# Graph network on one Trainium2 core: where VectorE adds a pair's gathered rows within its step of the first layer

## The chip, the cores and the metric

The kernel runs on one core of a Trainium2 chip. The metric is the device time of one execution in microseconds, as the median of several runs. The core's engines have a queue of instructions each: TensorE (PE in the profile; its weight loads are PEld), VectorE (DVE), ScalarE (ACT), GpSimd (POOL) and SyncE (SP). They run side by side and wait for each other through semaphores.

## The reference: what is computed

Two layers of a graph network over 6250 nodes of 128 features and 100,000 edges, the edges in ascending order of `dst`. Everything is fp32.

```python
def layer0(h, edge_index, edge_feat):
    msg_input = concatenate([h[src], h[dst], edge_feat], axis=-1)      # 128 + 128 + 16
    messages = silu(msg_input @ W1 + b1) @ W2 + b2
    agg = segment_sum(messages, dst, num_segments=6250)
    h_new = silu(concatenate([h, agg], axis=-1) @ W3 + b3) @ W4 + b4
    return h_new + h

def layer1(h, edge_index):
    z = (1.0 + eps) * h + segment_sum(h[src], dst, num_segments=6250)
    r = relu(z @ V1 + c1) @ V2 + c2 + h
    return relu(layernorm(r) * gamma + beta)

x = layernorm(x + layer0(x, (src, dst), edge_attr_16))
x = layernorm(x + layer1(x, (src, dst)))
```

The change lies in the first layer. `W1` is split by its rows there: the source's term `x @ W1[0:128] + b1` of every node is stored in DRAM as `src_term`, from which the rows of the edges' sources are gathered; the destination's and the edge features' terms come from matrix products.

## The kernel before, in words

**Pairs.** The edges are cut into 196 groups of 512, and two groups make a *pair*; there are 98 pairs. Since the edges are in order of `dst`, a pair's destinations lie within a window of 128 nodes. For each pair `k`:

- SyncE loads its destinations and edge features (`load_pair`, lines 719 and 733).
- GpSimd gathers the sources' rows of `src_term`: `gather_rows`, line 874, one indirect DMA for each 128 edges, eight for a pair, into a ring of eight slots `gath` (a slot holds a group's 512 rows of the four chunks). The gathers of pair `k` therefore wait until VectorE has read the rows of pair `k - 4`; each half waits on `rows_added` of its own.
- VectorE makes the one-hots that spread the window's terms over the edges (`windows`, line 1925) and those that sum the messages by destination (`one_hots`, line 1653).
- TensorE turns the edge features (`turn_ef`, lines 1202 and 1204) and forms the pre-activations without the source's term in `bank[0]` and `bank[1]` (`pre_sums`, lines 1234 and 1238, signal `pre_ps`). It starts on a bank when VectorE has read the pair before out of it (`rows_added`).
- VectorE adds the gathered rows: `add_rows`, line 1940, two instructions, from `bank[h]` and `gath` to `msg`, signal `rows_added` after each. For the first two pairs (`FROM_X`) it copies only.
- ScalarE applies SiLU to `msg` (`messages`, line 1024).
- TensorE sums the messages by destination into `bank[2]` or `bank[3]` (`message_sums`, 16 products of line 1254, then the degrees, line 1257, whose end signals `sums_ps`).
- VectorE adds that to the kept sums `S` and to the degrees `T` (`add_sums`, lines 1949, 1950 and 1953, signal `sums_added`).

**Beside the pairs.** Finished blocks of nodes ("units", every second step) go through the update and the layer norm: `hidden0`, `out0` and `turn_x1` on TensorE, `rows0` (line 2067 and on) and `ordered_norm0` on VectorE, `store0` and others on ScalarE. In steps 1 to 44 VectorE also sorts the edges by source for the second layer (`sort_edges`, compare and exchange in three instructions a stage, lines 1740 to 1748), with TensorE's transposes of the keys. In later steps the second layer's neighbour sums are begun ("early octets"): `load_early` on SyncE, `early_hots` on VectorE (lines 2002 and 2008), `early_rows` (line 1388) and `early_sums` (line 1401) on TensorE, `keep_early` (line 1069) on ScalarE, `add_early` on VectorE. The second layer follows, from about 1585 us to the end.

**The order of the work.** Each engine runs one loop of steps, and `steps` writes the order of a step out by hand: a list of stages, each with a lag. `of_pair(2, body)` calls `body` in step `s` for pair `s - 2`; the stages of a step are issued in the order of the list. VectorE's list (lines 2183 to 2187) is, for step `s`: unit rows, `add_early`, `windows` of pair `s - 1`, `one_hots` of pair `s - 2`, `ordered_norm0`, `add_sums` of pair `s - 3`, `sort_edges`, `early_hots`, and last `add_rows` of pair `s - 2`. TensorE's (lines 1518 to 1524) is: `early_kept`, `turn_ef` of pair `s - 1`, `pre_sums` of pair `s - 2`, `early_sums`, `early_rows`, `keys_taken`, `message_sums` of pair `s - 3`, `turn_x1`, `out0`, `hidden0`, `turn_keys`. ScalarE's (lines 1123 to 1127): the units' parts, `edge_features` of pair `s - 1` (line 1011), `window_x` (line 1003), `degrees` (line 1017), the first half of `messages` of pair `s - 2`, `keep_early`, the second half.

What the two adds wait for:

```python
def add_rows(k, m, q):
    dve.wait_ge(sums_ps, done(k - 2))              # msg of pair k - 2 has been summed
    ...
        dve.wait_ge(pre_ps, done(2 * k + h))
        ...
        dve.wait_ge(gathered[slot], 16 * CH * (q + 1))

def add_sums(k, m, q):
    ...
    dve.wait_ge(sums_ps, done(k))
    dve.wait_ge(sums_added, done(k - 1))
```

Of the kernel before, what the change touches and what calls it, by code (L numbers as in the profile page):

```python
# [57 lines left out]
def build(nc, x, src, dst, ef, W1, b1, W2, b2, W3, b3, W4, b4, eps, V1, c1, V2, c2, gamma, beta, out):  # L58
    N, E = x.shape[0], src.shape[0]
    NG = -(-E // GE)  # L60
    NPAIR = NG // 2
# [33 lines left out]
    with ExitStack() as ctx:  # L95
# [322 lines left out]
        def of_pair(lag, body):  # L418

            return lag, NPAIR, body  # L420

        def of_unit(lag, body):

            def at_even(i, m, q):
                if m % 2 == 0:
                    body(i // 2 if isinstance(i, int) else q * 2 + m // 2)
            return lag, 2 * UNITS, at_even

        def of_early(lag, body):

            return lag + FIRST_EARLY, EARLY, body
# [22 lines left out]
        def of_tiles(lag, body):  # L454

            return lag, {step: (n, first, count, n % 2) for n, (step, first, count, _, _) in enumerate(TILES1)}, body
# [98 lines left out]
        def either_order(eng, ordered, any_order):  # L555

            eng.wait_ge(order_known, 1)
            misfit = eng.value_load(misfit_count[0:1, 0:1], min_val=0, max_val=P * NPAIR + 3 * E)
            with eng.If(misfit > 0):
                eng.wait_ge(x1_out, landed(NT - 1))  # L560
                any_order()
            with eng.Else():
                ordered()
# [64 lines left out]
        def of_unit_in(first, last, lag, body):  # L628

            count, _, part = last - first, None, of_unit(0, lambda j: body(first + j))[2]  # L630
            return lag + 2 * first, 2 * count, part
# [16 lines left out]
        TURNS = (21, 22, 24, 25, 28, 29, 31, 32, 35, 36, 40, 41)  # L648
        TILES1 = tile_order()
        ENDS = [first + count for _, first, count, _, _ in TILES1].index(NT)  # L650

        def row(a):
# [875 lines left out]
        def _(dve):  # L1528
# [119 lines left out]
            def one_hots(first, read, made):  # L1648
                def body(k, m, q):
                    u = m % 2  # L1650
                    dve.wait_ge(read, done(k - 2))
                    shape = [P, 2 * CH, PW]
                    ve_.tensor_tensor(oh[:, u, :, :], iota_ps.unsqueeze(1).to_broadcast(shape),  # L1653
                                      dst_rel[:, ds((k + first) * (2 * CH), 2 * CH)].unsqueeze(2).to_broadcast(shape),
                                      ALU.is_equal).then_inc(made, 1)
                return body
# [515 lines left out]
            def any_order():  # L2172
# [10 lines left out]
            steps(dve, NPAIR - 2, range(1, SORTED + 2), at_steps({  # L2183
                5: weight_products, **{k + 2: lambda k=k: keep_from_x(k) for k in range(FROM_X)}}), *in_banks(9, rows0),
                  of_early(4, add_early), of_pair(1, windows), of_pair(2, one_hots(0, sums_ps, oh_made)),
                  of_unit(9, ordered_norm0), of_pair(3, add_sums), (0, NPAIR, sort_edges),
                  of_early(1, early_hots), of_pair(2, add_rows))
            either_order(dve, ordered1, any_order)


# [22 lines left out]
```

## Time and profile before

| what | value |
|---|---|
| median of 3 runs | 2191.78 us (2186.53 to 2193.09) |
| the profiled execution's own time | 2188.38 us |
| its span | 2186.6 us |
| mean granted TensorE clock | 0.773 |
| TensorE busy | 1421.2 us (65%) |
| TensorE's weight loads busy | 1166.2 us (53%) |
| GpSimd busy | 1105.7 us (51%) |
| VectorE busy | 975.1 us (45%) |
| ScalarE busy | 526.8 us (24%) |
| DMA | 214.15 MB, mean 98 GB/s |

The span is the time from the first to the last instruction of the profiled execution, its own time is what the metric gives for that same execution, and the median is over the unprofiled runs. Busy shares are means over both layers. In the rows further down, a row of a timeline has the start in us, the busy time, the engine, the line of the code, the operation, what it writes and reads, the shape and the count of instructions joined in the row; the bracket is the idle time ahead of it on that engine and what ended it ("issue" is nothing that the profile shows, "remote" a signal whose sender it can't name).

### The profile page before, as it was taken

The numbers are of one execution on the slowest core, as the hardware profiler recorded it, in microseconds if no ns is written. First come the engines' busy times: TensorE is split into PE (matmuls) and PEld (weight loads), VectorE is DVE, ScalarE is ACT, GpSimd is POOL, SyncE is SP. The second block draws the span as 40 slices with busy tenths as digits, with TensorE's granted clock in tenths as the row PEclk, the third lists the DMA queues.
The fourth block names the chain that finished last, engine by engine and source line by source line (L and its number), as shares of the span: only waits on it lengthen the run. The fifth ranks groups of instructions, "written<-read, shape, count | busy, mean of one in ns | idle before, by whom it ended". The sixth has DMA issues, their size and how long they took to land.

```text
span 2186.6 us, 31275 instructions
## 1 busy us (share of the span) xinstructions
PE 1421.2 (65%) x8173; PEld 1166.2 (53%) x8173; DVE 975.1 (45%) x2212; ACT 526.8 (24%) x1159; POOL 1105.7 (51%) x1161
## 2 busy tenths in 40 slices
PE   4654455554555556676666767676548888888884
PEld 4444344444445445454554545455437777777773
DVE  4345444343433333334343333333334656666565
ACT  2312222222223323233232333223301111111111
POOL 4554444444455555454554545455355656566660
PEclk8776667777677777676777777777669999999996
DMA  5321122222222423333232333332146555556640
GB/s 170 78 60 51 51 57 58 55 61 56 53 65 65 84 75 88 85 85 90 78 91 78 92 84 86 87 82 78 33 135 198 173 174 178 180 170 178 183 144 27
DMA packets 189124, 214.15 MB, mean 98 GB/s; under 512 B 60426, under 2 KB 149517, under 8 KB 189011
## 3 DMA queue, kind: packets, MB, share of 16 engines
q1 hardware_dynamic: 138399, 131.62, 19.9%
q0 software_dynamic: 36352, 74.52, 14.2%
q10 hardware_dynamic: 14260, 6.68, 1.1%
q8 instruction: 49, 0.80, 0.2%
q14 instruction: 64, 0.52, 0.1%
HBM read 202.74 MB, written 9.85 MB: 97 GB/s over the span
## 4 chain that ended last, share of the span: by engine, by line
another core or an unknown queue 35%; PE 22%; issue 19%; DVE 14%; DVEq 4%; ACT 3%; SPq 1%; DMA 1%; ACTq 1%; POOLq 0%; POOL 0%
PE bank L1254 5%; PE bank L1234 4%; PE bank L1238 3%; DVEq L1944 3%; DVE msg L1940 2%; PE bank L1401 2%; PE bank L1388 2%; PE bank L1439 2%; DVE bank L1740 1%; ACT S L1077 1%; DVE oh L1653 1%; DVE src_rows_f L1744 1%; PE bank L1257 1%; DVE src_rows_f L1748 1%
## 5 line engine op out<-in xcount | busy, mean ns | idle before, releaser
L874 POOL DMA_INDIRECT gath<-src_term,src_col x768 | 742.0, 966 | 743.6 <-DVE msg L1940 521.4
L1234 PE MATMUL bank<-terms 64*128 64x512 f32 x392 | 226.2, 1126 | 337.7 <-DVE msg L1940 333.3
L874 POOL DMA_INDIRECT gath<-layer_input,src_col x336 | 326.5, 972 | 221.1 <-PE bank L1367 123.2
L1949 DVE TENSOR_TENSOR S<-S,bank 128x128 f32 x98 | 28.3, 289 | 776.1 <-remote 439.8
L1024 ACT ACTIVATE msg<-msg 128x512 f32<-128x512 f32 x196 | 122.1, 631 | 963.3 <-DVE msg L1940 934.2
L1254 PE MATMUL bank<-oh,msg 128*128 128x128 f32 x1568 | 234.8, 297 | 65.8 <-issue 64.5
L1234 PEld LDWEIGHTS bank<-terms 64*128 64x128 f32 x392 | 72.2, 307 | 361.3 <-issue 283.7
L1238 PEld LDWEIGHTS bank<-terms 64*128 64x128 f32 x1568 | 222.2, 318 | 61.9 <-issue 61.6
L1254 PEld LDWEIGHTS bank<-oh,msg 128*128 128x128 f32 x1568 | 210.0, 208 | 82.7 <-issue 80.8
L1439 PE MATMUL bank<-S 128*128 128x288 f32 x672 | 192.5, 444 | 35.1 <-ACT S L1077 30.3
L1238 PE MATMUL bank<-terms 64*128 64x128 f32 x1568 | 201.4, 399 | 0.0
L1439 PEld LDWEIGHTS bank<-S 128*128 128x128 f32 x672 | 137.9, 211 | 81.2 <-issue 41.3
L1653 DVE TENSOR_TENSOR oh<-bank,dst_rel 128x1024 f32<-128x1024 f32 x140 | 170.6, 1218 | 0.0
L1202 PE MATMUL bank<-ident,ef_s 128*128 128x128 f32 x98 | 37.6, 384 | 180.7 <-ACT As L1069 127.1
L1367 PE MATMUL bank<-oh,gath 128*128 128x128 f32 x672 | 103.8, 289 | 58.0 <-issue 56.3
L1077 ACT COPY S<-bank 128x512 f32<-128x512 f32 x84 | 46.1, 588 | 391.7 <-remote 349.7
L2008 DVE TENSOR_TENSOR S<-bank,dst_of 128x2304 f32<-128x2304 f32 x44 | 112.3, 2555 | 55.5 <-PE bank L1439 24.2
L1367 PEld LDWEIGHTS bank<-oh,gath 128*128 128x128 f32 x672 | 89.8, 200 | 65.3 <-issue 64.7
L1940 DVE TENSOR_TENSOR msg<-bank,gath 128x512 f32<-128x512 f32 x192 | 123.0, 682 | 0.9 <-DVE dst_rows_f L1748 0.5
L1202 PEld LDWEIGHTS bank<-ident,ef_s 128*128 128x128 f32 x98 | 16.0, 163 | 195.3 <-issue 150.3
L2002 DVE TENSOR_SCALAR xT<-xT,even_odd 128x1024 f32<-128x1024 f32 x84 | 60.9, 766 | 23.5 <-remote 22.9
L1925 DVE TENSOR_SCALAR terms<-dst_bc,node_col 128x512 f32<-128x512 int32 x98 | 67.0, 684 | 7.0 <-issue 7.0
(221 smaller groups left out, 1950.0 us busy)
## 6 DMA issues: line engine op xcount, KB each, us to landing
dst_bc<-in_dst SPq DMA_DIRECT2D x195, 128.0 KB
xT<-sorted_src SPq DMA_DIRECT2D x42, 512.0 KB
xs<-layer_input SPq DMA_DIRECT2D x136, 128.0 KB
gath<-src_term,src_col POOLq DMA_INDIRECT x768
terms<-layer_input SPq DMA_DIRECT2D x88, 128.0 KB
near_b<-layer_input SPq DMA_DIRECT2D x88, 128.0 KB
msg<-layer_input SPq DMA_DIRECT2D x80, 128.0 KB
ef_s<-in_edge_attr SPq DMA_DIRECT2D x97, 64.0 KB
```

Source lines behind the costliest of these rows:

```text
L874: g.indirect_dma_start(out=to[:, j * D:(j + 1) * D], out_offset=None, in_=table[0:rows, :], in_offset=bass.IndirectOffsetOnAxis(ap=indices ...
L1024: a.activation(of, of, ACT.Silu).then_inc(msg_made, 1)
L1077: a.copy(rows_kept[:, h, :], bank[h][:, :]).then_inc(rows_kept_made, 1)
L1234: mm(bank[h][:, :], ef_b[own[h], u, 0:P], wef_of[own[h], :], start=True, stop=False)
L1238: made = mm(bank[h][:, j * D:(j + 1) * D], dst_is[own[h], u, j, :], ef_b[own[h], u, P:2 * P], start=False, stop=last)
L1254: mm(bank[2 + u][:, 0:PW], msg[:, 2 * u + c // CH, c % CH * D:(c % CH + 1) * D], oh[:, u, c, :], start=c == 0, stop=c == 2 * CH - 1)
L1367: last = mm(bank[2 + u][:, 0:PW], gath[:, s, c % CH * D:(c % CH + 1) * D], oh[:, u, c, :], start=c == 0, stop=c == 2 * CH - 1)
L1439: last = mm(bank[4][:, 0:DW], rows_kept[:, c // CH, c % CH * D:(c % CH + 1) * D], dst_hot[:, u, c, :], start=o % LATE == 0 and c == 0, sto ...
L1653: ve_.tensor_tensor(oh[:, u, :, :], iota_ps.unsqueeze(1).to_broadcast(shape), dst_rel[:, ds((k + first) * (2 * CH), 2 * CH)].unsqueeze(2). ...
L1925: ve_.tensor_scalar(dst_is[:, u, :, :], dst_bc[:, u, :].rearrange("n (p j) -> n j p", j=CH), node_col[:, ds(k, 1)], None, ALU.is_equal).th ...
L1940: ve_.tensor_tensor(to, bank[h][:, :], gath[:, slot, :], ALU.add).then_inc(rows_added, 1)
L2008: ve_.tensor_tensor(hot, iota1_ps.unsqueeze(1).to_broadcast(shape), dst_of[:, ds(first, count)].unsqueeze(2).to_broadcast(shape), ALU.is_e ...
```

## The change

In VectorE's list of stages `of_pair(2, add_rows)` moves from the last place to the place behind `one_hots`, ahead of `ordered_norm0`, `add_sums`, `sort_edges` and `early_hots`. Nothing else changes.

```diff
--- before.py
+++ after.py
@@ -2183,8 +2183,8 @@
             steps(dve, NPAIR - 2, range(1, SORTED + 2), at_steps({
                 5: weight_products, **{k + 2: lambda k=k: keep_from_x(k) for k in range(FROM_X)}}), *in_banks(9, rows0),
                   of_early(4, add_early), of_pair(1, windows), of_pair(2, one_hots(0, sums_ps, oh_made)),
-                  of_unit(9, ordered_norm0), of_pair(3, add_sums), (0, NPAIR, sort_edges),
-                  of_early(1, early_hots), of_pair(2, add_rows))
+                  of_pair(2, add_rows), of_unit(9, ordered_norm0), of_pair(3, add_sums), (0, NPAIR, sort_edges),
+                  of_early(1, early_hots))
             either_order(dve, ordered1, any_order)
```

## Rows read from the trace of the kernel before

**Rows 1.** The page's chain of waits that ended last, by engine.
```profile
another core or an unknown queue 35%; PE 22%; issue 19%; DVE 14%; DVEq 4%; ACT 3%; SPq 1%; DMA 1%; ACTq 1%; POOLq 0%; POOL 0%
```

**Rows 2.** List of waits, whole span: total us, times, longest us.
```profile
POOL gath L874 <- DVE msg L1940: 525.5, 93, 9.2
DVE S L1949 <- remote: 439.8, 54, 10.0
...
PE bank L1234 <- DVE msg L1940: 333.3, 45, 11.6
```

**Rows 3.** Windows, line 1949 alone: us, VectorE busy (count), clock, DMA share, GB/s.
```profile
117.00:1560.00 1443.00, 26.86 (x93) 0.72 0.28 72
131.00:787.00 656.00, 11.85 (x41) 0.71 0.24 59
879.00:1492.00 613.00, 11.55 (x40) 0.72 0.32 86
```

**Rows 4.** Timeline, two steps of the sorting stage, 505 to 546 us.
```profile
511.28 0.29 DVE L1949 TENSOR_TENSOR S<-S,bank 128x128 f32 x1 [6.66 <-remote]
...
512.52 1.29 DVE L1940 TENSOR_TENSOR msg<-bank,gath 128x512 f32<-128x512 f32 x2
...
513.36 2.58 PE L1234 MATMUL bank<-terms 64*128 64x512 f32 x4 [5.01 <-DVE msg L1940]
513.49 1.05 POOL L874 DMA_INDIRECT gath<-src_term,src_col  x1 [4.47 <-DVE msg L1940]
...
514.32 1.22 DVE L1653 TENSOR_TENSOR oh<-bank,dst_rel 128x1024 f32<-128x1024 f32 x1
...
519.56 0.38 PE L1257 MATMUL bank<-ident,deg_col 128*1 128x128 f32 x2
...
522.41 0.96 POOL L874 DMA_INDIRECT gath<-src_term,src_col  x1 [0.31 <-issue]
525.20 0.29 DVE L1949 TENSOR_TENSOR S<-S,bank 128x128 f32 x1 [9.66 <-remote]
...
531.55 1.29 DVE L1940 TENSOR_TENSOR msg<-bank,gath 128x512 f32<-128x512 f32 x2 [0.25 <-DVE dst_rows_f L1748]
...
544.50 0.29 DVE L1949 TENSOR_TENSOR S<-S,bank 128x128 f32 x1 [6.68 <-remote]
```

**Rows 5.** Timeline, one step of the later stage, 1018 to 1035 us.
```profile
1018.37 0.96 POOL L874 DMA_INDIRECT gath<-src_term,src_col  x1 [4.99 <-DVE msg L1940]
...
1019.37 0.29 DVE L2067 SCALAR_TENSOR_TENSOR v<-xt,b_bc 128x128 f32<-128x128 f32 x1 [0.68 <-DMA xt<-in_x]
...
1020.86 0.69 DVE L1925 TENSOR_SCALAR terms<-dst_bc,node_col 128x512 f32<-128x512 int32 x1 [0.26 <-issue]
...
1027.20 0.95 POOL L874 DMA_INDIRECT gath<-src_term,src_col  x1 [0.30 <-issue]
...
1029.16 0.27 PE L1254 MATMUL bank<-oh,msg 128*128 128x128 f32 x1 [1.78 <-issue]
...
1030.60 0.58 PE L1257 MATMUL bank<-ident,deg_col 128*1 128x128 f32 x2
...
1031.38 0.29 DVE L1949 TENSOR_TENSOR S<-S,bank 128x128 f32 x1 [6.39 <-PE bank L1257]
...
1033.32 1.28 DVE L1940 TENSOR_TENSOR msg<-bank,gath 128x512 f32<-128x512 f32 x2
```

**Rows 6.** Timeline, the first layer's last steps, 1545 to 1568 us.
```profile
1545.59 2.58 PE L1234 MATMUL bank<-terms 64*128 64x512 f32 x4 [3.23 <-issue]
...
1554.64 0.96 POOL L874 DMA_INDIRECT gath<-layer_input,bridge_rows  x1 [0.31 <-issue]
...
1559.40 0.29 DVE L1949 TENSOR_TENSOR S<-S,bank 128x128 f32 x1 [11.63 <-PE bank L1257]
...
1560.91 2.58 PE L1234 MATMUL bank<-terms 64*128 64x512 f32 x4 [0.87 <-DVE msg L1940]
...
1567.81 0.29 DVE L1949 TENSOR_TENSOR S<-S,bank 128x128 f32 x1 [2.59 <-PE bank L1257]
```

## The prediction

> **What bounds the kernel now.** I read the page's chain of waits first: the largest share of the chain that ended last, 35%, is time that the profile can't name, ahead of TensorE's 22% and VectorE's 14% [rows 1]. No engine is simply full, so the list of waits comes next. Three of its waits meet at one place: TensorE's line 1234 (pre-activations) waits 333.3 us for VectorE's line 1940, the add of the gathered rows; GpSimd's gathers wait 525.5 us for the same line; and VectorE stands 439.8 us ahead of line 1949, the add of a pair's sums, for something unnamed [rows 2]. Then the period of a step, from the count of line 1949: 93 steps in 1443 us between 117 and 1560 us, 15.5 us each; in the sorting stage 41 in 656 us (16.0), in the later stage with early octets 40 in 613 us (15.3) [rows 3].
>
> What one step is made of stands in the timeline. In two steps of the sorting stage [rows 4] VectorE's sums' add comes at 511.28, 525.20 and 544.50, its rows' add at 512.52 and 531.55. The first step sorts next to nothing (1.24 us from sums' add to rows' add), the second sorts at length (6.35 us); from rows' add to the next sums' add they take 12.68 and 12.95 us. So the whole difference of the periods, 13.9 against 19.3 us, is what VectorE does between its two adds. After the rows' add, TensorE's pre-activations start (513.36) and GpSimd's eight gathers for the pair four ahead (513.49), a train below. TensorE's last message product is on record at 519.56, yet the sums' add, which waits for that product alone, starts at 525.20: not when TensorE's record ends but 1.83 us after the last gather's (522.41 + 0.96). The later stage is alike [rows 5]: a train from 1018.37 to 1028.15, message products with gaps of up to 1.78 us until 1030.60, the sums' add at 1031.38.
>
> The trace holds a test of this [rows 6]. Where two trains join (the last gather ends at 1554.64 + 0.96 = 1555.60), pre-activations that start at 1545.59 are followed by the sums' add at 1559.40, 13.8 us later. One step on there is no gather, and the same work takes from 1560.91 to 1567.81, 6.9 us. I read it so: while a train runs, most of TensorE's signals reach the others only after its end. The loop is: rows' add, train, release, sums' add, sorting or early one-hots, rows' add.
>
> **What the change does to it.** No instruction is added or removed. Two adds per pair move ahead of normalisation, sums' add, sorting and early one-hots of the same step. They issue no DMA. Their waits are for sums two pairs old, for gathers issued four pairs ago, and for the pre-activations of their own pair, which TensorE makes ahead of the message products of the same step. GpSimd's gathers follow the adds as before. SyncE's loads follow windows, early one-hots and TensorE, each a step ahead of its use.
>
> Queued behind the adds, 1.3 us later (two adds in one row of 1.29 us [rows 4]), are now: normalisation, read by a store and by a transpose of the next step; the sums' add, of which TensorE's message products want the one two pairs back; the sort, read in the next step; the early one-hots, read by the next step's early products. Each has a step of slack as cover, so I price these at nothing; without it they cost 1.3 us in 93 steps, 121 us.
>
> What goes: at the release the pre-activations' signal is there no later than the sums', so VectorE does the rows' add at once. The stretch from rows' add to the next release stays; that from sums' add to rows' add leaves the loop and lies beside the train. In the sorting stage it is the period less the stretch that stays, 16.0 - 12.8 (mean of 12.68 and 12.95) = 3.2 us, in 41 steps 131 us. In the later stage it is 1033.32 - 1031.38 = 1.94 us [rows 5], in 40 steps 78 us. For the 12 other steps of the 93 I take 1.75, between 1.24 and the mean of the sorting stage: 21 us. Sum: 230 us.
>
> Does it fit beside a train? The longest that VectorE has to do there is the 6.35 us, the rows' add 1.29, windows and one-hots 1.73 (from 513.81, the end of the rows' add, to 515.54) and a unit's rows 1.49 (1019.37 to 1020.86 [rows 5]): 10.9 of 12.7 us. It fits; what is longer would come back in full.
>
> Sorting ran beside an idle GpSimd and will run beside gathers; the trace has no row for that pair. Below, nothing excludes a cost of zero and nothing suggests a gain; above, all of the 2.0 us of sorting in a mean step (3.2 less the 1.24 of a step that sorts next to nothing) lengthens the train, 80 us in 41 steps. Nearest rows: the gather beside the windows takes 1.05 us, the last of the train, with VectorE idle, 0.96 [rows 4]. I take that 0.1 us per step, 4 us, and leave it in the rounding. Here the Trainium skill speaks against the change ("GPSIMD Engine Reference", Key points): GpSimd shares its SBUF interfaces with VectorE, and contends with VectorE's instructions in a two-port mode or with two SBUF inputs. By that rule the upper bound would hold and the sum would be 230 - 80 = 150 us; the 0.1 us of the row agrees with it in sign and not in size.
>
> Against the profiled execution (2188.4 us, span 2186.6) this makes 2188.4 - 230 = 1958 us; the median of the runs is 3.4 us above it, so 1961.
>
> **The rivals.** *Slower: the sums miss the release.* If the message products are not done at the release, their signal falls into the next train, which the rows' add has just set off. VectorE then stands at the sums' add until that train's release, and after it come sums, sorting or early one-hots, and the next step's unit rows, windows and one-hots, all ahead of the next rows' add. The last three were beside the train before: 1.73 + half of 1.49 (one step in two) = 2.5 us per step are added to the loop, 93 x 2.5 = 230, 2420 us. For it: in [rows 5] the products end 0.8 us ahead of the sums' add, and a train starts 0.97 us after the rows' add [rows 4], so the margin is small in the later stage. Against: in [rows 4] they are on record 5.6 us before. It decides where half of the steps miss, as one that misses loses what another gains (2.5 us each); with a third missing the time is 2115.
>
> *Faster: the train itself bounds.* If TensorE's signals come out while a train runs, trains join, and a step is eight gathers. One takes 1.27 us from start to start (513.49 to 522.41 is seven of them), 10.2 us: 93 x (15.5 - 10.2) = 493 us less, 1699. Against: the joined trains of [rows 6] held their signals to the end. The Trainium skill ("Perfetto Trace Analysis", Tensor Engine Instruction) has the recorded end of a matrix product as an estimate, and its signal as sent when PSUM has acknowledged the last byte. By that rule TensorE may just be at work until 525.20, nothing is held, the slower rival falls away and TensorE without its gap brings this case; the 6.9 us of [rows 6] speak against it.
>
> *No change.* VectorE may be as late by another wait (gathers landing, the unit's signals, the pre-activations themselves), and the stretch is only moved: 2192.
>
> **How the numbers follow.** The main case has 0.63, with a spread of its own of 1895 to 2025 (a release 0.7 us earlier or later in 93 steps is 65 us). Trains that join in part or wholly have 0.15 (1699 to 1895), gathers lengthened beside the sort (up to 2188.4 - 150 + 3.4 = 2042) and steps that miss in part together 0.07 (2025 to 2170), no change 0.04, slower 0.11. Faster is 0.63 + 0.15 + 0.07 = 0.85; within 0.3%, about what a measurement of this kernel can tell from no change, 0.04; slower 0.11. The range takes the main case, four fifths of the joined trains (0.12) and seven tenths of the parts (0.05), 1735 to 2130, and leaves out 0.20.
>
> **What would show it.** Right: line 1940 comes behind 1653 and ahead of 1949 in each step; VectorE's long wait moves from line 1949 to 1940; the period is 12.8 us in the sorting stage, alike with and without sorting, and 13.4 in the later one; GpSimd idles some 2.8 us between trains; line 1234's wait for 1940 shrinks. Wrong: VectorE idle ahead of 1949 for a whole train (slower rival); hardly a gap between trains (the train bounds); periods that still carry the sorting. The second layer, from 1585 us on, should be as before.

## The result, and the profile after

Median 2020.46 us of 10 runs (2001.13 to 2042.62), against 2190.18 us of 10 runs before: a ratio of 0.921, 95% interval 0.919 to 0.924. The change gains 170 us, where 230 were forecast. The profiled execution took 2034.79 us, 14 more than the median, with a span of 2033.0; it is one of the slower of this kernel's runs, so the spans and counts below are those of this one execution.

The page's chain that ended last, by engine (cf. [rows 1]):

```profile
another core or an unknown queue 29%; PE 26%; issue 19%; DVE 14%; DVEq 6%; ACT 3%; ACTq 1%; SPq 1%; DMA 1%; POOLq 0%; POOL 0%
```

The time without a name fell from 35% to 29%, and is still the largest share. The list of waits, with the lines that answer to [rows 2] and line 1940's own:

```profile
POOL gath L874 <- DVE msg L1940: 366.3, 81, 12.0
...
DVE S L1949 <- remote: 272.9, 27, 16.0
...
DVE msg L1940 <- issue: 92.4, 27, 6.8
...
PE bank L1234 <- DVE msg L1940: 57.3, 25, 5.0
```

GpSimd's wait for the rows' add fell by 159 us, line 1234's from 333 to 57. VectorE's long wait was to move from line 1949 to 1940. It did so in part: line 1949 still stands 273 us, in half as many waits as before (27 for 54), of up to 16.0 us. Under all names together VectorE stood 414 us ahead of line 1949, where it was 776 before (of which 297 us were put down to line 1257), and 171 us ahead of line 1940, where it was 1. Windows of 40 steps each of the sorting and the later stage, line 1949 alone (us, VectorE busy and count, clock, DMA share, GB/s):

```profile
144.60:708.10 563.50, 11.50 (x40) 0.70 0.28 69
780.00:1346.80 566.80, 11.55 (x40) 0.79 0.35 93
```

14.1 and 14.2 us a step, where [rows 3] have 16.0 and 15.3 and the forecast had 12.8 and 13.4. A step that goes as forecast, in the timeline:

```profile
413.74 0.29 DVE L1949 TENSOR_TENSOR S<-S,bank 128x128 f32 x1 [1.39 <-issue]
...
414.48 0.95 POOL L874 DMA_INDIRECT gath<-src_term,src_col  x1 [0.30 <-issue]
...
415.74 0.96 POOL L874 DMA_INDIRECT gath<-src_term,src_col  x1 [0.30 <-issue]
...
418.32 0.38 PE L1257 MATMUL bank<-ident,deg_col 128*1 128x128 f32 x2
...
419.44 0.42 DVE L1748 TENSOR_TENSOR src_rows_f<-src_rows_f,bank 112x256 f32<-112x256 f32 x1
...
420.78 0.96 POOL L874 DMA_INDIRECT gath<-src_term,src_col  x1 [0.30 <-issue]
...
423.68 1.29 DVE L1940 TENSOR_TENSOR msg<-bank,gath 128x512 f32<-128x512 f32 x2 [0.92 <-issue]
...
424.64 0.95 POOL L874 DMA_INDIRECT gath<-src_term,src_col  x1 [2.90 <-DVE msg L1940]
...
427.33 0.29 DVE L1949 TENSOR_TENSOR S<-S,bank 128x128 f32 x1 [1.69 <-issue]
```

The sums' add is at 413.74. Behind it VectorE sorts until 419.86, beside the gathers. The train's last gather ends at 421.74, the rows' add follows at 423.68, and the next sums' add at 427.33. The whole sort is off the loop. The step behind it goes otherwise (the same view, the next 21 us):

```profile
431.43 0.38 PE L1257 MATMUL bank<-ident,deg_col 128*1 128x128 f32 x2
...
433.69 0.95 POOL L874 DMA_INDIRECT gath<-src_term,src_col  x1 [0.30 <-issue]
434.31 0.69 DVE L1940 TENSOR_TENSOR msg<-bank,gath 128x512 f32<-128x512 f32 x1
...
435.26 0.95 POOL L874 DMA_INDIRECT gath<-src_term,src_col  x1 [0.62 <-DVE msg L1940]
436.41 0.69 DVE L1940 TENSOR_TENSOR msg<-bank,gath 128x512 f32<-128x512 f32 x1 [1.42 <-remote]
...
441.40 0.37 PE L1238 MATMUL bank<-terms 64*128 64x128 f32 x1 [1.76 <-issue]
...
444.07 0.95 POOL L874 DMA_INDIRECT gath<-src_term,src_col  x1 [0.31 <-issue]
...
447.98 0.29 DVE L1949 TENSOR_TENSOR S<-S,bank 128x128 f32 x1 [10.88 <-remote]
```

TensorE's last message product is on record at 431.81, earlier than the train's end at 434.64. Yet at 434.31 VectorE does the first rows' add: the pre-activations' signal had come out early. GpSimd therefore stops for only 0.62 us before the next train (435.26), which ends at 445.02, and the sums' add comes at 447.98, 2.96 us behind that. The two trains have joined, and sums that are done at 431.8 by TensorE's record reach VectorE only behind both. It is not VectorE alone: ScalarE's line 1062, which reads what TensorE has turned by 432.07 (line 1290), starts at 448.00. Meanwhile TensorE's single products of line 1238 have pauses of 1.0 to 1.8 us between them.

By the starts of line 1949, 12 of the 40 sorting steps last over 17.5 us. In each, the next train starts at most 1.7 us behind the one before, and the sums' last product ended at most 8.1 us into the step. These 12, with the 11 short steps behind them, take 15.05 us on average; the 17 others 12.79, though singly they take from 10.7 to 16.9 us, and in two of them (14.8 and 16.9 us) trains join as well. In the later stage 10 of 40 are as long. There the trains don't join (pauses of 2.7 us and more), but the products end 12.3 to 15.5 us into the step, beside the train that the rows' add has set off. With the 10 steps behind them these take 14.13 us, the 20 others 14.21.

### The profile page after: what moved, and what is told of

Its sections match the earlier page's. It is cut to its first block, busy times and chain, and to the rows that moved or that the text cites. A ratio compares the mean times of both kernels' runs of the same rounds, so it can differ in the third digit from the quotient of the medians.

```text
span 2033.0 us, 31269 instructions
## 1 busy us (share of the span) xinstructions
PE 1429.2 (70%) x8173; PEld 1149.0 (57%) x8173; DVE 979.1 (48%) x2212; ACT 535.3 (26%) x1159; POOL 1105.6 (54%) x1161
## 4 chain that ended last, share of the span: by engine, by line
another core or an unknown queue 29%; PE 26%; issue 19%; DVE 14%; DVEq 6%; ACT 3%; ACTq 1%; SPq 1%; DMA 1%; POOLq 0%; POOL 0%
PE bank L1439 6%; PE bank L1415 4%; PE bank L1254 4%; DVEq L1944 4%; PE bank L1367 2%; DVE msg L1940 2%; PE bank L1238 2%; PE bank L1234 2%; PE bank L1388 2%; DVE bank L1740 1%; DVE src_rows_f L1744 1%; DVE oh L1653 1%; DVE terms L1925 1%; PE bank L1401 1%
## 5 line engine op out<-in xcount | busy, mean ns | idle before, releaser
L1254 PE MATMUL bank<-oh,msg 128*128 128x128 f32 x1568 | 280.5, 346 | 59.4 <-issue 48.0
L1254 PEld LDWEIGHTS bank<-oh,msg 128*128 128x128 f32 x1568 | 262.2, 257 | 73.8 <-issue 59.0
L1238 PEld LDWEIGHTS bank<-terms 64*128 64x128 f32 x1568 | 168.8, 234 | 163.8 <-issue 162.3
L1238 PE MATMUL bank<-terms 64*128 64x128 f32 x1568 | 184.8, 324 | 92.1 <-issue 90.8
L1234 PE MATMUL bank<-terms 64*128 64x512 f32 x392 | 165.2, 810 | 68.2 <-DVE msg L1940 57.3
L1388 PE MATMUL bank<-xs,xTs 128*128 128x128 f32 x384 | 80.1, 376 | 102.7 <-ACT terms L1011 87.1
L1388 PEld LDWEIGHTS bank<-xs,xTs 128*128 128x128 f32 x384 | 72.3, 276 | 123.7 <-issue 116.5
L1234 PEld LDWEIGHTS bank<-terms 64*128 64x128 f32 x392 | 48.4, 225 | 96.4 <-issue 60.8
L1032 ACT ACTIVATE hid<-bank,b_col 128x128 f32<-128x128 f32 (+1 forms) x48 | 17.6, 366 | 246.8 <-remote 208.7
L1011 ACT COPY terms<-bank 128x256 f32<-128x256 f32 x98 | 36.3, 370 | 169.3 <-remote 134.9
```

The source lines that it names most:

```text
L1234: mm(bank[h][:, :], ef_b[own[h], u, 0:P], wef_of[own[h], :], start=True, stop=False)
L1238: made = mm(bank[h][:, j * D:(j + 1) * D], dst_is[own[h], u, j, :], ef_b[own[h], u, P:2 * P], start=False, stop=last)
L1254: mm(bank[2 + u][:, 0:PW], msg[:, 2 * u + c // CH, c % CH * D:(c % CH + 1) * D], oh[:, u, c, :], start=c == 0, stop=c == 2 * CH - 1)
L1388: last = mm(rows_early_ps[:, c * D:(c + 1) * D], hot_early[:, u, w, c * P:(c + 1) * P], near_early[:, u, c, w, :], start=w == 0, stop=w == 1)
```

## The experiments

Theory A is the prediction's: a gather train holds what TensorE signals until it ends, and the move took VectorE's work between its adds out of the loop. Theory B: nothing is held, TensorE is only slow. Each ratio is to the kernel before on the same chip. The first four ran beside a median of 2190.9 us, the next four beside 2154.0, the last two beside 2153.7. Windows are again 40 sorting and 40 later steps, with the line of the sums' add. Stage means from rows' add to sums' add are taken over the 40 starts of both lines. Diffs are against the changed kernel where nothing else is said.

**e1_mid: half of the move.**

```diff
-  of_pair(2, add_rows), of_unit(9, ordered_norm0), of_pair(3, add_sums), (0, NPAIR, sort_edges),
-  of_early(1, early_hots))
+  of_unit(9, ordered_norm0), of_pair(3, add_sums), of_pair(2, add_rows), (0, NPAIR, sort_edges),
+  of_early(1, early_hots))
```

> The rows' add stands behind the sums' add and ahead of sorting and early one-hots: half of the move. Theory A (a gather train holds TensorE's signals to its end, and the move took what VectorE did between its two adds out of the loop): the sums' add with its 1.24 us stays in the loop, sorting leaves it, and no sums can miss a release. Periods 12.8 + 1.2 = 14.0 us in the sorting stage and 13.4 + 1.2 = 14.6 later, no step above 17.5 us; 2188 less 40 x 2.0, 40 x 0.75 and some 7 for the rest makes 2071, 2055 to 2085. Theory B (nothing is held; TensorE is only slow, and gains as its pre-activations start earlier): nearly the whole gain comes with the sort, 2020 to 2035. Theory C (the steps whose sums miss the release cost more than the sums' add in the loop): below 2015.

2031.1 us, ratio 0.927 (0.926 to 0.929).

```profile
142.60:681.10 538.50, 11.55 (x40) 0.75 0.27 70
765.10:1333.90 568.80, 11.56 (x40) 0.75 0.34 93
```

```profile
344.93 0.29 DVE L1949 TENSOR_TENSOR S<-S,bank 128x128 f32 x1 [9.01 <-remote]
...
345.61 1.29 DVE L1940 TENSOR_TENSOR msg<-bank,gath 128x512 f32<-128x512 f32 x2
...
346.56 0.95 POOL L874 DMA_INDIRECT gath<-src_term,src_col  x1 [3.38 <-DVE msg L1940]
...
353.35 0.38 PE L1257 MATMUL bank<-ident,deg_col 128*1 128x128 f32 x2
...
355.51 0.95 POOL L874 DMA_INDIRECT gath<-src_term,src_col  x1 [0.30 <-issue]
358.45 0.29 DVE L1949 TENSOR_TENSOR S<-S,bank 128x128 f32 x1 [6.59 <-remote]
```

13.5 and 14.2 us per step. The time fell where B had it, and A's number was 40 us too high, but the rows show A's mechanism. The stretch from rows' add to sums' add (345.61 to 358.45, mean of the stage 12.77) is as long as before (12.75), and the train starts at its beginning. What I had wrong is the price of the sums' add in the loop: 0.7 us (344.93 to 345.61), not 1.2. All steps are alike, none above 15.3 us. So nearly the whole gain comes from taking sorting and early one-hots off the loop; moving ahead of the sums' add as well wins 0.7 us in a good step and gives it back in the long ones. Theory C did not hold: at ratios of 0.921 and 0.927 the full move is still a little ahead.

**e2_paced: the full move, and gathers that wait for the sums.**

```diff
                     if g >= RING:
+                        if g % 2 == 0:
+                            pool.wait_ge(sums_ps, done(k - RING // 2 - 1))
                         pool.wait_ge(rows_added, done(g - RING))
```

> The changed order, with one wait more: GpSimd starts a pair's gathers only when the sums of the pair ahead of the one whose rows they replace are signalled. Theory A: no trains join, no sums miss a release, no step above 17.5 us; the sorting stage goes from 14.1 to 12.5 to 13 us per step (45 to 60 us less), the later stage stays near 14.2 as TensorE's products end late there: 1950 to 1985. Theory B (joined trains and late sums are a consequence of slow TensorE, not its cause): a wait more can only hold the gathers back, 2020 or more.

1931.0 us, ratio 0.882 (0.880 to 0.884), faster than the changed kernel and better than I had expected.

```profile
135.40:616.90 481.50, 11.56 (x40) 0.75 0.31 79
699.40:1235.40 536.00, 11.55 (x40) 0.79 0.35 98
```

12.0 and 13.4 us per step, the longest 15.6. One wait more on GpSimd's side takes the joined trains and the long steps away. The sorting stage gains 82 us by it, more than the 54 that it had fallen short of the forecast, and its steps are shorter than the 12.5 to 13 us that theory A had. The rows show why A is too strict:

```profile
574.50 0.69 DVE L1942 TENSOR_TENSOR msg<-bank,gath 128x512 f32<-128x512 f32 x1 [2.62 <-issue]
...
578.17 0.95 POOL L874 DMA_INDIRECT gath<-src_term,src_col  x1 [0.30 <-issue]
```

Line 1942 is the rows' add in this kernel. By the code its other two waits, for sums two pairs old and for gathers issued four pairs ago, are long met, so here it waits for the pre-activations; it gets them in the middle of a train, which runs from 569.17 to 579.12. In the sorting stage 19 of the 80 rows' adds come so, after a wait of more than 1.2 us and 0.5 to 4.6 us ahead of a train's end. So TensorE's signals are late beside a train, but not all are held to its end.

Before the change this wait was there without being written: the rows' add, which frees the ring, stood behind the sums' add.

**e3_thin_after and e4_thin_before: a quarter of the gathers, in the changed order and in that of before.** Three quarters of the gathered rows are left out.

```diff
-                    gather_rows(A_d, N, g % RING, ..., gathered[g % RING])
+                    gather_rows(A_d, N, g % RING, ..., gathered[g % RING], count=1)
```

(with the waits on `gathered` counted accordingly)

> The changed order with one gather of 128 rows per group instead of four in the first layer (three quarters of the gathered rows are left out, what the ring held before is added in their place): two gathers per pair, 2.2 us of train. Theory A: hardly anything is held, a step is TensorE's own 6.9 us or VectorE's work, 7 to 9.5 us: 1450 to 1590. Theory B: the gathers are not what TensorE waits for, and the time stays within 5% of 2020.

1464.0 us, ratio 0.668 (0.667 to 0.669).

```profile
106.80:433.70 326.90, 11.42 (x40) 0.89 0.26 70
479.30:793.90 314.60, 11.52 (x40) 1.00 0.41 117
```

> The order of before, with one gather of 128 rows per group instead of four in the first layer (the same rows left out). Theory A: the loop is TensorE's 6.9 us, the sums' add and the sorting or early one-hots, 9 to 11 us per step: 1600 to 1770, and slower than the changed order with the same gathers by 1.5 to 3 us per step. Theory B: within 5% of 2190.

1847.9 us, ratio 0.844 (0.843 to 0.846).

```profile
119.30:569.20 449.90, 11.56 (x40) 0.80 0.20 49
645.30:1159.10 513.80, 11.56 (x40) 0.80 0.26 72
```

8.2 and 7.9 us per step in the changed order, as A had it and far from B's 1920 or more in all, at a granted clock of 0.89 and 1.00. In the order of before it is 11.2 and 12.8, more than A's 9 to 11, and the 1847.9 us lie above A's range of 1600 to 1770, though far below B's 2080 or more. The two orders lie 3.1 and 4.9 us apart per step, where A had 1.5 to 3. The stretch from rows' add to sums' add takes a mean of 7.96 us in the sorting stage, but 10.88 in the later one, with hardly a train and a granted clock of 0.80 (before: 12.75 and 13.38, at 0.71 and 0.72). So the other six gathers, with the lower clock beside them, add 4.8 us to that stretch in the sorting stage and only 2.5 in the later one, where TensorE is busy for 9.1 of the 10.88 us.

**e5_narrow_mid: the gathers of e1_mid with few bytes.** 124 of the 128 elements of each gathered row are left out.

```diff
-                        out=to[:, j * D:(j + 1) * D], out_offset=None, in_=table[0:rows, :],
+                        out=to[:, j * D:j * D + wide], out_offset=None, in_=table[0:rows, :],
...
-                    gather_rows(A_d, N, g % RING, ..., gathered[g % RING])
+                    gather_rows(A_d.rearrange("n (a c) -> (n a) c", c=4), N, g % RING, ..., gathered[g % RING], wide=4)
```

> The order of e1_mid (rows' add between the sums' add and the sort), whose steps are even, with gathers of 4 elements per row in place of 128 in the first layer (the other 124 of each row keep what the ring held before): as many gather instructions of GpSimd, a thirty-second of their bytes. If GpSimd's issuing of gathers is what holds TensorE: 12.5 to 13 us from rows' add to sums' add in the sorting stage as in e1_mid, 2015 to 2040 in all. If the bytes moved hold it: that stretch falls towards the 8.0 us of e4_thin_before, the later one from 13.5 to 10.9, and the time to some 1700, at most 1800.

1999.2 us (two runs), ratio 0.928 (0.926 to 0.930), that of e1_mid.

```profile
138.20:671.40 533.20, 11.49 (x40) 0.76 0.16 33
753.70:1312.90 559.20, 11.54 (x40) 0.75 0.25 58
```

The DMA's 33 and 58 GB/s are half and six tenths of e1_mid's, the steps 13.3 and 14.0 us long. It is not the bytes. What is left are GpSimd's gather instructions and the 128 rows that each asks for.

**e9_three_mid: six gathers per pair instead of eight, in the order of e1_mid** (`count=3`; a quarter of the gathered rows is left out).

> The order of e1_mid with three gathers of 128 rows per group instead of four in the first layer (a quarter of the gathered rows is left out): six gathers per pair. If the release comes a fixed time after the train's end: from rows' add to sums' add 0.97 + 5 x 1.27 + 0.96 + 1.8 = 10.1 us in the sorting stage (12.8 in e1_mid), and 11 to 12 later, where e4_thin_before took 10.9 with hardly a train; a ratio of 0.82 to 0.85 to the kernel before. If each gather slows TensorE by a share of its own, between e4_thin_before and e1_mid: 11.6 us in the sorting stage and 12.8 later, a ratio of 0.87 to 0.89.

1765.3 us, ratio 0.820 (0.818 to 0.822), at the lower edge of the first case.

```profile
122.60:557.90 435.30, 11.56 (x40) 0.82 0.30 75
627.30:1086.50 459.20, 11.56 (x40) 0.85 0.39 104
```

```profile
352.37 1.29 DVE L1940 TENSOR_TENSOR msg<-bank,gath 128x512 f32<-128x512 f32 x2
...
359.70 0.95 POOL L874 DMA_INDIRECT gath<-src_term,src_col  x1 [0.30 <-issue]
...
362.37 0.29 DVE L1949 TENSOR_TENSOR S<-S,bank 128x128 f32 x1 [3.64 <-remote]
```

The last gather ends at 360.65, the sums' add comes 1.72 us later. From rows' add to sums' add the stage's mean is 10.19 us (10.1 expected; 11.6 by the other case), the later stage's 10.73. The other case would be 11.2 by a straight line between two gathers' 7.96 and eight's 12.77, still too long. Over the 40 sorting steps the sums' add comes 1.85 us behind the last gather's end on average, where it is 1.90 in e1_mid and 1.88 in the kernel before, and one alone of these 120 sums' adds starts ahead of a train's end. So in these orders the release goes with the train's end, at a granted clock of 0.82 as at 0.75.

**e6_pad_before and e7_pad_after: more VectorE work behind the sums' add,** in the kernel before and in the changed one. The diff is cut: the tile `idle` and the counter `idled` are declared as well, and the list of stages is that of either kernel.

```diff
+            def pad(k, m, q):
+                dve.wait_ge(idled, done(k - 1))
+                ve_.tensor_scalar(idle[:, :], ..., ALU.is_equal).then_inc(idled, 1)
...
-  of_pair(3, add_sums),
+  of_pair(3, add_sums), of_pair(3, pad),
```

> The order of before, with one more VectorE instruction of some 1.8 us per step behind the sums' add (1536 elements into a tile that nobody reads). Theory A: it lies between sums' add and rows' add, in the loop, and costs its whole length in each of some 97 steps: 2190 + 175 = 2365, 2340 to 2390. If VectorE's time is hidden already: 2190 to 2215.

2235.5 us, ratio 1.038 (1.036 to 1.040).

```profile
L1960 DVE TENSOR_SCALAR idle<-iota_w,node_col 128x1536 f32<-128x1536 f32 x98 | 98.2, 1002 | 0.4 <-issue 0.4
```

```profile
145.00:819.40 674.40, 11.52 (x40) 0.70 0.22 56
913.10:1545.20 632.10, 11.54 (x40) 0.72 0.30 84
```

The instruction takes 1.00 us, not the 1.8 that I had put it at: 98 us in all, of which the time grew by 81. In the order of before, VectorE's work between its adds costs five sixths of its length.

> The changed order with the same instruction more behind the sums' add. Theory A: it lies beside the gather train, and costs only in the steps whose sums miss the release (22 of 80) and in the longest sorting steps: 2020 + 20 to 70 = 2040 to 2090. If there is no room beside the train: 2195.

1965.7 us, ratio 0.911 (0.908 to 0.913).

```profile
135.00:647.10 512.10, 11.44 (x40) 0.73 0.29 75
748.40:1297.50 549.10, 11.52 (x40) 0.81 0.35 95
```

Not a cost: the ratio without the instruction was 0.921. So it lies beside the train, as A says. By the ratios it even gains 1%, which nobody had expected; but the two kernels ran beside different medians, and their runs spread over 35 and 41 us. The traces don't explain a gain: there are 13 steps above 17.5 us instead of 22, but more trains join, not fewer (35 in the two stages start at most 1.7 us behind the one before, against 14 in the changed kernel). So a joined train doesn't make a long step by itself; what else it takes stays open.

**e8_paced_places and e10_sums_first: further from e2_paced.** In e8_paced_places the reads of the sums' place move:

```diff
-  of_pair(2, add_rows), of_unit(9, ordered_norm0), of_pair(3, add_sums),
+  of_pair(3, places), of_pair(2, add_rows), of_unit(9, ordered_norm0), of_pair(3, add_sums),
```

> As e2_paced, with the three register reads that give the sums' place (2.1 us ahead of the sums' add) made ahead of the rows' add, where VectorE mostly waits for the release. If VectorE's own chain of rows' add, sums' add, sorting and one-hots sets the steps of e2_paced: 1890 to 1920. If the train and its release set them: 1925 to 1937.

1885.9 us, ratio 0.875 (0.872 to 0.877), against 0.882 for e2_paced; by the ratio 1916 us beside the first chip's 2190.9, within the first case.

```profile
134.20:609.40 475.20, 11.52 (x40) 0.74 0.31 80
686.50:1202.20 515.70, 11.28 (x40) 0.78 0.38 102
```

The later stage goes from 13.4 to 12.9 us. Of this some 0.2 are the faster chip's (an estimate: 13.4 x 2154.0 / 2190.9 = 13.2); the rest, some 0.3 us, speaks for a part of VectorE's own chain in that stage's step. This is the fastest of the kernels that leave nothing out.

In e10_sums_first TensorE's `message_sums` also goes ahead of `early_sums` and `early_rows`:

```diff
-  of_early(3, early_sums), of_early(2, early_rows), (0, NPAIR, keys_taken), ..., of_pair(3, message_sums),
+  (0, NPAIR, keys_taken), ..., of_pair(3, message_sums), of_early(3, early_sums), of_early(2, early_rows),
```

> As e8_paced_places, with TensorE's message products ahead of the early octets' products in a step. If the later stage is set by when the sums are signalled (the gathers wait for them there): its 12.9 us fall to 12 to 12.5, the sorting stage stays at 11.9, a ratio of 0.855 to 0.87 to the kernel before. If the early products only move to the place of the sums, in the way of the pre-activations or of the octets' own chain: 0.873 to 0.885.

1911.6 us, ratio 0.887 (0.884 to 0.890): worse than e8_paced_places and a little above the second case.

```profile
135.60:610.90 475.30, 11.52 (x40) 0.75 0.33 80
689.20:1238.70 549.50, 11.26 (x40) 0.81 0.35 96
```

The sorting stage keeps 11.9 us; the later goes up to 13.7, with two steps above 17.5 us. The octets' products now stand behind the message products; whether they hold the step up there, and what waits for them, was not followed.

## Why the prediction was right, and which step missed

- **What bounds the kernel** held: the loop of rows' add, train, release, sums' add and VectorE's work. e9_three_mid shows the release following the train's end, e6_pad_before the work between the adds costing five sixths of its length, and e1_mid the same stretch of 12.8 us with the sort taken out.
- **Cover at no price** held: in the list of waits after the change, no engine is named as waiting more than 9 us in all for any line of the normalisation, sums' add, sort or early one-hots. The second layer lost 3 us.
- **The term that was mis-sized** is the stretch that stays. In spans, sorting gained 40 x (16.02 - 14.09) = 77 us where 131 stood, the later stage 40 x (15.35 - 14.17) = 47 where 78 stood, the other first-layer steps and the start 32 where 21 stood; less the second layer's 3 this makes 153 of 230. That 2020 us lies in the main case's own spread (1895 to 2025) is luck: the spread was written for a release 0.7 us earlier or later, which is not what happened.
- **The step that failed** is "at the release the pre-activations' signal is there no later than the sums'". It is there no later, and that is the trouble: often it is there before the release. The rows' add then sets off the next train while the sums are still held, and the two trains hold them as one. The forecast had all the parts. It had seen that joined trains hold to the end ([rows 6]), and used it only against the faster rival; it had the sums missing the release, but for products not yet made. In the sorting stage they were made. The 12 long steps and the 11 behind them took 15.05 us there; the other 17 took the forecast's 12.8 on average, but were not alike, as it had them. 23 x 2.26 is 52 of the 54 us by which this stage fell short, and e2_paced, where the gathers wait for the sums, has no long step. Two of the forecast's signs of being wrong are in the rows of the joined step: VectorE idle ahead of line 1949 for a whole train (10.88 us until 447.98) and hardly a gap between trains (0.62 us). Just ahead of [rows 6] the trace of before also held a warning that the forecast passed over:

```profile
1544.07 0.29 DVE L1949 TENSOR_TENSOR S<-S,bank 128x128 f32 x1 [4.49 <-remote]
...
1544.29 0.95 POOL L874 DMA_INDIRECT gath<-layer_input,bridge_rows  x1 [0.30 <-issue]
```

  There a sums' add waits and starts while the first of the two trains still runs (until 1545.24): a signal came out beside a train, and the rows' add behind it made the trains join.
- **In the later stage** the rival's mechanism is there as it was written (products beside the next train), but its price is not: long and short steps together cost no more than the rest. All of them take 14.2 us instead of 13.4. e4_thin_before has TensorE busy for 9.1 of the 10.88 us of that stretch; why a step comes to 14.2 us beside the train is not settled.
- **Sorting beside gathers.** The sort's copy, nearly always alone before and mostly beside gathers after (31 of the 44; by line and shape):

```profile
L1740 DVE COPY bank<-src_rows_f 112x256 f32<-112x256 f32 x44 | 18.5, 420 | 1.0
```

```profile
L1740 DVE COPY bank<-src_rows_f 112x256 f32<-112x256 f32 x44 | 18.5, 421 | 1.0
```

It takes 420 and 421 ns, and the gathers beside it still start 1.26 us apart (414.48, 415.74; 1.27 in [rows 4]). The upper bound of 80 us for this did not come. The Trainium skill ("GPSIMD Engine Reference", Key points) has GpSimd contend with VectorE's instructions in a two-port mode or with two SBUF inputs. The forecast took this as speaking for its upper bound. But line 1740 reads one tile in SBUF and writes a bank in PSUM, and lines 1744 and 1748 read one tile of each, so none of the three has two SBUF inputs, and 420 ns against 421 does not test that rule.
- **What TensorE does meanwhile** was read too simply. Its signals are late, but so are some of its products: beside the train of 411.96 they follow each other closely until 419.75, beside the second of the joined trains they have pauses of 1.0 to 1.8 us. The Trainium skill ("Perfetto Trace Analysis", Tensor Engine Instruction (MATMUL, LD_WEIGHTS)) has a product's recorded end as an estimate. So whether signals are kept or products really end late, the records can't tell. In the orders of the kernel before and of e1_mid the lateness ends with the train, as e9_three_mid shows; in e2_paced some signals come out earlier.
- The granted clock of the sorting stage was 0.70 in the changed kernel and 0.75 in e1_mid and e2_paced. What part of the long steps is clock was not separated.

## What to carry to other kernels

When a step is moved ahead of another, list what it releases, and which waits the old order implied for that: here the gathers waited for the sums only because the rows' add stood behind them. If such a wait was worth having, write it out where it belongs (one wait on GpSimd's queue, 0.921 to 0.882) instead of in the order of another engine. And evidence found against one rival has to be priced as a rival of its own: joined trains were in the rows, with their 13.8 us.

## What the runs showed of the hardware

TensorE's progress hangs on GpSimd's gathers although it reads nothing that they write at that time: with eight gathers per pair, rows' add to sums' add takes 12.8 us in the sorting stage, with six 10.2, with two 8.0, and with eight of a thirty-second of the bytes still 12.6. The four ran on chips where the kernel before takes 2154 to 2191 us, and the granted clock rose from 0.75 to 0.80 and 0.82 with fewer gathers; but the release stays 1.8 to 1.9 us behind the train's end with eight gathers, with six, and with few bytes. Also unexpected was that 1 us more of VectorE work per step cost the changed kernel nothing.
